# A tile's rows turned by VectorE in 32x32 blocks, from four piecewise loads, in the expert stage of a gated attention and mixture-of-experts block

## The chip, the cores and the metric

The kernel runs on one core of one Trainium2 chip. The metric is the device time of one execution in microseconds (us), as the median of three runs; the profile shows one further execution of the same program, whose own time stands beside its span below. PE is TensorE (PEld its weight loads), DVE is VectorE, ACT is ScalarE, POOL is GpSimd and SP is SyncE, which here only issues DMA transfers.

## What is computed

The block adds a gated cross attention to `x` and then a gated mixture of experts. The change touches the second part alone:

```python
x = x + jnp.tanh(g_xattn[0]) * _L0_xattn_ref(_layernorm(x), ctx_2048, ctx_2048)
x = x + jnp.tanh(g_ffn[0]) * _L0_ffn_ref(_layernorm(x), ...)
# _L0_ffn_ref, for 2048 tokens of H = 512, E = 16 experts of F = 256, TOP_K = 4:
g = jnp.einsum('th,ehf->tef', x, w_gate)
u = jnp.einsum('th,ehf->tef', x, w_up)
act = jax.nn.silu(g) * u * combine[:, :, None]     # combine is zero but for the 4 chosen experts
moe_out = jnp.einsum('tef,efh->th', act, w_down)
out = moe_out + sigmoid(x @ w_sh_expert_gate) * shared   # a shared expert of 1408 columns
```

All of it is in float32. A product of float32 accuracy is made from three PE matmuls: each operand is split into an upper part (rounded to PE's fast format) and a lower part (the rest), and upper x upper, upper x lower and lower x upper are summed.

## The kernel before

The program has an attention part (up to about 450 us) and an expert part. In the expert part each token's row is copied (scattered) to the places of its four experts in `xs_dram`, a DRAM tensor of 79 tiles of 128 rows, sorted by expert. Four chunks of the shared expert run first, then the 79 tiles, then the last two chunks, while the tiles' results are gathered back.

The stage of the 79 tiles is a software pipeline written out by hand: each engine has its own function `tile(i, j)` (with j = i % 2 for the buffer), run for tiles 0 and 1, then in a loop of two tiles a turn, then for the last three. For tile i:

- **SP** loads the 128 rows of 512 floats into `x_rows[j]` with one transfer (`load_rows`, L1025), three tiles ahead, once the buffer's last rows are turned (`xt_done`), and stores a finished tile (`store_rows`, L1029). `x_rows` and `res` are parts of the tensor that the profile calls `stage`.
- **PE** turns the rows, so that the 512 columns lie along the partitions: four 128x128 transposes into PSUM, `xt_ps` (`turn_rows`, L1528), two tiles ahead. `xt_ps` and the product `gu_ps` are both in the tensor that the profile calls `score_ps`.
- **ACT** copies the turned rows to the upper part of `x_split` (`upper_rows`, L1176), and **DVE** subtracts to get the lower part (`lower_rows`, L1409; `xlo_done`).
- **PE** makes gate and up together: 12 matmuls (4 column groups k by 3 terms) of 512 columns into `gu_ps` (`up`, L1547). Which expert's weights it takes is read from a table (`weights_of`, L1533 and L1534), so their place is a register's.
- **ACT** takes the tanh (L1191), **DVE** makes the gated hidden rows in two passes (L1414, L1419; `ehid_done`), **PE** turns them in two transposes (`turn_hidden`, L1559), ACT and DVE split them again (L1199, L1424; `htlo_done`).
- **PE** makes the down product in six matmuls (`down_rows`, L1570), ACT copies it to `res` (`result`, L1182).

On PE the order within `tile(i)` is: table of the next tile, rows of tile i + 2, hidden rows of tile i, gate and up of tile i + 1, down of tile i. On ACT: tanh of i, result of i - 1, upper rows of i + 2, upper hidden rows of i. On DVE: the two hidden passes of i, lower rows of i + 2, lower hidden rows of i. On SP: load of i + 3, then store of i - 1, which waits for its result. All waits are on semaphores, in the order of each engine's queue.

The weights of an expert come in three transfers on POOL's queue (`load_expert`, L122 and L124), column group k holding rows 128 k + p of gate and up on partition p; POOL splits them (L1066, L1068) while the expert before is at work.

## Time and profile before

| what | us |
|---|---|
| median of 3 runs (lowest to highest) | 1276.43 (1275.04 to 1277.37) |
| the profiled execution | 1275.34 |
| its span in the trace | 1273.6 |
| PE busy | 1167.9 (92%) |
| DVE busy | 728.7 (57%) |
| ACT busy | 512.5 (40%) |
| POOL busy | 607.8 (48%) |
| stage of the tiles, first tanh to last | 741.2 to 1126.8 |

The profiled execution took 1.7 us more than its span, for what lies around the span. The mean granted clock of PE is 0.985 of full speed. The busy share is a mean over stages with different limits, so the rows below are taken from the stage of the tiles, apart from three that show how transfers of other shapes run. A DMA share is a mean over the core's 16 DMA engines.

### The profile page before, as it was taken

What the parts mean: (1) busy time and instruction counts of PE and PEld (TensorE: products, weight loads), DVE (VectorE), ACT (ScalarE), POOL (GpSimd) and SP (SyncE); (2) the same over time, 40 slices, a digit from 0 to 9 for tenths busy, and PEclk for the clock granted to TensorE, in tenths of its full rate; (3) what the DMA queues carried; (4) which work ended last, traced back from release to release, by engine and by line L of the source; (5) the groups of instructions that cost most, each with busy time, mean ns of one, the idle gap of its engine ahead of it and who ended that gap; (6) DMA issues with size and microseconds to landing.
All of it is one profiled execution on the core that took longest, in us unless ns stands there. A gap on an engine that the chain in (4) does not pass through costs nothing.

```text
span 1273.6 us, 21793 instructions
## 1 busy us (share of the span) xinstructions
PE 1167.9 (92%) x6020; PEld 777.4 (61%) x6021; DVE 728.7 (57%) x1082; ACT 512.5 (40%) x1056; POOL 607.8 (48%) x603
## 2 busy tenths in 40 slices
PE   2998888888889988999979999999999999999996
PEld 0333333333333335887758777787777777778885
DVE  5788787877877704784234443333333333337877
ACT  1577777767767751111111133333333333321110
POOL 3245544455454235036845336546464563317753
PEclk9999999999999989999979999999999999999998
DMA  9366665665765316955542344544545555423655
GB/s 241 111 176 176 201 179 153 184 181 162 199 165 151 84 42 245 400 183 188 208 173 65 134 131 158 197 160 168 193 155 185 177 170 191 149 75 102 180 165 181
DMA packets 104815, 214.58 MB, mean 168 GB/s; under 512 B 12352, under 2 KB 17472, under 8 KB 104768
## 3 DMA queue, kind: packets, MB, share of 16 engines
q1 hardware_dynamic: 85408, 152.08, 38.8%
q0 software_dynamic: 18016, 61.88, 14.7%
q8 instruction: 25, 0.41, 0.1%
q10 hardware_dynamic: 1344, 0.04, 0.1%
q14 instruction: 22, 0.18, 0.0%
HBM read 117.48 MB, written 91.75 MB: 164 GB/s over the span
## 4 chain that ended last, share of the span: by engine, by line
PE 58%; issue 2%; DVE 1%; DVEq 0%; ACT 0%; another core or an unknown queue 0%
PE score_ps L135 18%; PE score_ps L1547 17%; PE d_ps L1502 9%; PE d_ps L1570 8%; PE score_ps L1528 3%; PE d_ps L1559 1%; PE d_ps L1455 1%; DVE y_all L1349 1%; DVE y_all L1337 0%; DVE hid L1363 0%; DVEq L158 0%; DVE th L1357 0%; PE score_ps L1464 0%; DVE hid L1419 0%; DVE th L1414 0%
## 5 line engine op out<-in xcount | busy, mean ns | idle before, releaser
L659 DVE TENSOR_REDUCE maxima<-score_ps 128x2 f32<-128x1024 f32 x256 | 303.9, 1219 | 89.4 <-PE score_ps L749 76.1
L606 ACT ACTIVATE probs<-sb_ps 128x512 f32<-128x512 f32 x512 | 263.0, 600 | 29.4 <-PE sb_ps L776 29.3
L135 PE MATMUL score_ps<-yn_t,w_split 128*128 128x512 f32 x1056 | 259.2, 402 | 12.0 <-issue 8.7
L135 PEld LDWEIGHTS score_ps<-yn_t,w_split 128*128 128x128 f32 x1056 | 201.8, 192 | 64.2 <-issue 12.5
L1547 PE MATMUL score_ps<-w_split,x_split 128*128 x948 | 236.8, 398 | 0.0
L1547 PEld LDWEIGHTS score_ps<-w_split,x_split 128*128 128x128 f32 x948 | 172.3, 188 | 33.2
L1066 POOL CAST w_split<-w_raw 128x1024 fp32r<-128x1024 f32 x63 | 65.9, 1046 | 250.3 <-POOLq L1136 135.9
L1068 POOL TENSOR_TENSOR w_split<-w_raw,w_split 128x1024 fp32r<-128x1024 f32 x63 | 152.2, 2415 | 5.2
L787 PE MATMUL o_ps<-probs,v_t 128*32 128x512 f32 x1024 | 139.7, 618 | 0.0
L749 PE MATMUL score_ps<-stack 48*128 48x512 f32 x256 | 102.8, 500 | 25.4 <-DMA stack<-q_dram 16.2
L1502 PE MATMUL d_ps<-w_split,h_split 128*128 128x512 f32 x528 | 124.8, 391 | 0.8 <-DVE tables L1324 0.7
L1570 PE MATMUL d_ps<-w_split,h_rows 128*128 x474 | 120.3, 389 | 0.0
L776 PE MATMUL sb_ps<-stack 50*128 50x512 f32 x256 | 101.6, 469 | 13.1 <-ACT probs L606 7.9
L1502 PEld LDWEIGHTS d_ps<-w_split,h_split 128*128 128x128 f32 x528 | 98.8, 188 | 23.4 <-issue 1.3
L1414 DVE SCALAR_TENSOR_TENSOR th<-th,score_ps 128x256 f32<-128x256 f32 x79 | 33.3, 421 | 138.1 <-ACT th L1191 138.1
L1091 POOL DMA_INDIRECT ring<-res_dram,pos x64 | 72.1, 1126 | 81.8 <-DMA res_dram<-stage 41.6
L1409 DVE TENSOR_TENSOR x_split<-score_ps,x_split 128x512 fp32r<-128x512 f32 x79 | 54.6, 692 | 98.1 <-ACT x_split L1176 98.1
L776 PE MATMUL sb_ps<-late_stack 50*128 50x512 f32 x256 | 98.0, 461 | 13.2 <-ACT probs L606 9.7
L749 PE MATMUL score_ps<-late_stack 48*128 48x512 f32 x256 | 103.1, 471 | 0.0
L1570 PEld LDWEIGHTS d_ps<-w_split,h_rows 128*128 128x128 f32 x474 | 89.0, 188 | 18.5
L1161 ACT ACTIVATE h_split<-hid 128x512 fp32r<-128x512 f32 x44 | 27.8, 633 | 177.3 <-DVE hid L1363 159.7
L1191 ACT ACTIVATE th<-score_ps 128x256 f32<-128x256 f32 x79 | 30.4, 385 | 170.9 <-PE score_ps L1547 170.9
(148 smaller groups left out, 1348.7 us busy)
## 6 DMA issues: line engine op xcount, KB each, us to landing
xs_dram<-zero SPq DMA_DIRECT2D x1, 20224.0 KB, 58.8
stage<-xs_dram SPq DMA_DIRECT2D x79, 256.0 KB, 2.7
res_dram<-stage SPq DMA_DIRECT2D x79, 256.0 KB, 2.0
k_dram<-k_hi SPq DMA_DIRECT2D x16, 512.0 KB, 2.9
q_dram<-q_hi SPq DMA_DIRECT2D x16, 512.0 KB, 3.4
w_raw<-in_L_ffn_w_gate_dram POOLq DMA_DIRECT2D x16, 512.0 KB
w_raw<-in_L_ffn_w_up_dram POOLq DMA_DIRECT2D x16, 512.0 KB
w_raw<-in_L_ffn_w_down_dram POOLq DMA_DIRECT2D x16, 512.0 KB
```

The costliest lines, as they stand in the source:

```text
L135: mm = pe.matmul(dst[i], w[:, k, f * P:(f + 1) * P], self.yn_t[:, b, k, t * self.SPAN:(t + 1) * self.SPAN], start=(n == 0), stop=(n == 3 * ...
L606: act.activation(probs[:, c % 2, head(j)[2], :], sb_ps[:, bank_of_score(HG * c + j), :], ACT.Exp, scale=SCALE).then_inc(exp_done, 1)
L659: dve.tensor_reduce(maxima[q % 2][:, :].rearrange("p (h u) -> p u h", u=8)[:, u, :], sa_ps[:, pair_of_unit(q, g, u), :, :], AX_X, ALU.max) ...
L749: mm = pe.matmul(sa_ps[:, pair, hf, :], q_stack[i][rows, u // 4, at:at + P], k_stack[i][rows, u // 4, :], start=True, stop=True)
L776: pe.matmul(sb_ps[:, bank_of_score(e), :], k_stack[s.q][rows, p, c * P:(c + 1) * P], q_stack[s.q][rows, p, :], start=True, stop=True).then ...
L787: mm = pe.matmul(o_ps[32 * j:32 * j + 32, :], v_t[q % 2][:, c, j, :], probs[:, c % 2, j, :], start=(c == 0), stop=(c == KC - 1))
L1066: pool.tensor_copy(hi, raw).then_inc(w_hi_done, 1)
L1068: pool.tensor_tensor(lo, raw, hi.bitcast(F32), ALU.subtract).then_inc(w_lo_done, 1)
L1091: pool.indirect_dma_start(out=ring[i][:, :], out_offset=None, in_=res_dram[:, :], in_offset=bass.IndirectOffsetOnAxis(ap=pos[:, n:n + 1], ...
L1502: mm = pe.matmul(d_ps[i][:, :], h_split[t % 2][:, a, f, i * P:(i + 1) * P], w[:, f, :], start=(n == 0), stop=(n == 3 * c.tiles - 1))
L1547: mm = pe.matmul(gu_ps[j], x_split[j][:, b, k, :], w_split[:, bass.ds(at + (a * 3 * ex.PIECE + k * 2 * FE), 2 * FE)], start=(n == 0), stop ...
L1570: mm = pe.matmul(o_ps[j][:, :], h_rows[j][:, a, f, :], w_split[:, bass.ds(at + (b * 3 * ex.PIECE + 2 * ex.PIECE + f * D), D)], start=(n == ...
```

## The change

Three things change together.

1. *The load.* A tile's 128 rows come in four transfers of 32 rows each. A piece puts the 32 rows' columns 128 q to 128 q + 127 on partitions 32 q to 32 q + 31, so each of its runs is 512 bytes. Its source in DRAM is written as 4 column groups by 32 rows by 128 columns, its destination as 128 partitions by 128 columns.
2. *The turning.* DVE's block transpose turns each 32x32 block in one instruction over 512 columns, from `x_rows` to `xt_ps`. With the layout above, partition p then holds columns 4 p to 4 p + 3, as the four groups c. So the gate and up weights are loaded with rows 4 p + k on partition p, and ACT's and DVE's splitting passes read `xt_ps` with the groups and blocks exchanged (`turned_rows`, `split_rows`). DVE turns the rows of tile i + 2 at the head of its `tile(i)`.
3. *PE's order.* PE's four transposes of the rows are gone. The first quarter (k = 0, three matmuls) of the next tile's gate and up product stands ahead of the transposes of the hidden rows, and the other nine matmuls behind them. For tiles 0 and 1 the turning waits for the last hidden pass of the early chunks, as PE's did.

```diff
     def load_expert(self, eng, e, landed):
...
-                          self.we[i][e].rearrange("(k p) f -> p k f", p=P)).then_inc(landed, 16)
+                          self.we[i][e].rearrange("(p k) f -> p k f", p=P)).then_inc(landed, 16)
...
+    def turned_rows(j):
+        return xt_ps[j].rearrange("p (b c i) -> p c b i", b=4, c=KC)
+
+    def split_rows(j, a):
+        return x_split[j][:, a, :, :].rearrange("p c (b i) -> p c b i", b=4)
...
         def load_rows(i, j):
-            sp.dma_start(x_rows[j][:, :], xs_dram[bass.ds(i * P, P), :]).then_inc(x_loaded[j], 16)
+            for b in range(4):
+                sp.dma_start(x_rows[j][:, b * P:(b + 1) * P],
+                             xs_dram[bass.ds(i * P + 32 * b, 32), :].rearrange("i (q y) -> q i y", q=4)).then_inc(x_loaded[j], 16)
...
-            act.activation(x_split[j][:, 0, :, :].rearrange("p k t -> p (k t)"), xt_ps[j], ACT.Copy).then_inc(xhi_done, 1)
+            act.activation(split_rows(j, 0), turned_rows(j), ACT.Copy).then_inc(xhi_done, 1)
...
+        def turn_rows(i, j):
+            if first_two(i):
+                dve.wait_ge(hid_done, TILES_A)
+            dve.wait_ge(x_loaded[j], 64 * (i // 2) + 64 if isinstance(i, int) else 64 * pair[0] + 128)
+            if not first_two(i):
+                dve.wait_ge(xlo_done, i - 1)
+            dve.transpose(xt_ps[j].rearrange("p (b c i) -> p b c i", b=4, c=KC),
+                          x_rows[j][:, :].rearrange("p (b i c) -> p b c i", b=4, c=KC)).then_inc(xt_done, 1)
...
-            dve.tensor_tensor(x_split[j][:, 1, :, :].rearrange("p k t -> p (k t)"), xt_ps[j],
-                              x_split[j][:, 0, :, :].rearrange("p k t -> p (k t)").bitcast(F32), ALU.subtract).then_inc(xlo_done, 1)
+            dve.tensor_tensor(split_rows(j, 1), turned_rows(j), split_rows(j, 0).bitcast(F32), ALU.subtract).then_inc(xlo_done, 1)
...
         def tile(i, j):                                  # DVE
+            if ahead(i):
+                turn_rows(i + 2, j)
             dve.wait_ge(eth_done, i + 1)
...
         def tile(i, j):                                  # PE
             last = isinstance(i, int) and i == NTILE - 1
-            following = None if last else weights_of(i + 1)
-            if ahead(i):
-                turn_rows(i + 2, j)
+            if not last:
+                following = weights_of(i + 1)
+                up(i + 1, 1 - j, following, (0,))
             turn_hidden(i, j)
             if not last:
-                up(i + 1, 1 - j, following)
+                up(i + 1, 1 - j, following, range(1, KC))
                 down_rows(i, j)
```

On SP, from the staging of the rows to the loop over the tiles, the order before is this (each row a line of the program, an operation, and out<-in with the size written; "ISA" and "REGISTER_ALU" are register operations):

```order
L1020 DMA stage<-yn_dram 128x512 x16
L1025 DMA stage<-xs_dram 128x512 x5
L1029 DMA res_dram<-stage 128x512
L991 UNCONDITIONAL_BRANCH
L991 ISA
L1025 ISA
L1025 DMA stage<-xs_dram 128x512
```

and now:

```order
L1028 DMA stage<-yn_dram 128x512 x16
L1034 DMA stage<-xs_dram 128x1x128 x20
L1039 DMA res_dram<-stage 128x512
L992 UNCONDITIONAL_BRANCH
L992 ISA
L1034 ISA
L1034 DMA stage<-xs_dram 128x1x128
```

Five loads of whole tiles have become twenty pieces, in the same place.

On PE, in the loop, from the second table load of a tile to its first matmul behind the hidden rows' transposes, the order before is:

```order
L1534 ISA
L1534 TENSOR_LOAD tables
L1534 ISA x2
L1528 MATMUL score_ps<-ident,stage 128x128 x4
L1559 MATMUL d_ps<-ident,hid 128x128 x2
L1541 REGISTER_ALU
L1547 ISA
L1547 MATMUL score_ps<-w_split,x_split 128x512
```

and now:

```order
L1555 ISA
L1555 TENSOR_LOAD tables
L1555 ISA x2
L1563 REGISTER_ALU
L1570 ISA
L1570 MATMUL score_ps<-w_split,x_split 128x512
L1570 ISA
L1570 MATMUL score_ps<-w_split,x_split 128x512 x2
L1582 MATMUL d_ps<-ident,hid 128x128 x2
L1570 ISA
```

The four transposes are gone, and three matmuls of gate and up with their register operations stand in their place.

On DVE, for the loop's first tile, the order before is:

```order
L1414 SCALAR_TENSOR_TENSOR th<-th,score_ps 128x256
L1418 REGISTER_ALU
L1419 SCALAR_TENSOR_TENSOR hid<-th,score_ps 128x256
L1408 REGISTER_ALU
L1409 TENSOR_TENSOR x_split<-score_ps,x_split 128x512
L1424 TENSOR_TENSOR h_rows<-d_ps,h_rows 128x256
```

and now:

```order
L1422 ISA
L1423 STREAM_TRANSPOSE score_ps<-stage 128x512
L1436 SCALAR_TENSOR_TENSOR th<-th,score_ps 128x256
L1440 REGISTER_ALU
L1441 SCALAR_TENSOR_TENSOR hid<-th,score_ps 128x256
L1427 REGISTER_ALU
L1428 TENSOR_TENSOR x_split<-score_ps,x_split 128x512
L1446 TENSOR_TENSOR h_rows<-d_ps,h_rows 128x256
```

The block transpose stands ahead of the tile's two hidden passes.

## Rows read from the trace of the kernel before

**Rows 1.** The page's parts 1 and 2: busy us of the engines, DMA rate by slice

```profile
PE 1167.9 (92%) x6020; PEld 777.4 (61%) x6021; DVE 728.7 (57%) x1082; ACT 512.5 (40%) x1056; POOL 607.8 (48%) x603
...
GB/s 241 111 176 176 201 179 153 184 181 162 199 165 151 84 42 245 400 183 188 208 173 65 134 131 158 197 160 168 193 155 185 177 170 191 149 75 102 180 165 181
```

**Rows 2.** The tanh's line: count, ns min/median/max, first and last start in us

```profile
L1191 ACT ACTIVATE th<-score_ps x79: 383/384/386, 741.2 to 1126.8; 128x256 f32<-128x256 f32 x79
```

**Rows 3.** The chain of work, 895 to 912 us: start us, us, what

```profile
900.83 0.63 PE score_ps L1528 x4
901.46 0.22 PE d_ps L1559 x2
901.67 2.77 PE score_ps L1547 x12
904.44 1.36 PE d_ps L1570 x6
905.80 0.44 PE score_ps L1528 x4
...
910.55 0.18 issue
910.73 0.63 PE score_ps L1528 x4
```

**Rows 4.** Waits, 760 to 1100 us: who for whom, us in total, times, longest

```profile
DVE th L1414 <- ACT th L1191: 118.8, 69, 1.8
...
PEld score_ps L1528 <- issue: 22.8, 48, 0.6
```

**Rows 5.** Windows: us, busy us (instructions) by engine, PEclk, DMA share, GB/s

```profile
760.00:1100.00 340.00, 334.75 (x1649) 269.84 (x1648) 127.69 (x274) 124.06 (x275) 185.89 (x135) 1.00 0.51 172
```

**Rows 6.** DMA, 760 to 1100 us: packets, MB, engines' share; issues, KB, landing us

```profile
q1 hardware_dynamic: 19712, 35.89, 30.8%
q0 software_dynamic: 6218, 22.65, 19.7%
...
res_dram<-stage SPq DMA_DIRECT2D x69, 256.0 KB, 2.0
stage<-xs_dram SPq DMA_DIRECT2D x68, 256.0 KB, 2.7
```

**Rows 7.** Timeline, 905 to 911 us: start, us, engine line op [idle before]

```profile
905.92 0.60 ACT L1182 ACTIVATE stage<-d_ps 128x512 f32<-128x512 f32 x1 [1.06 <-PE d_ps L1570]
...
907.65 0.41 DVE L1424 TENSOR_TENSOR h_rows<-d_ps,h_rows 128x256 fp32r<-128x256 f32 x1
...
910.70 0.42 PEld L1528 LDWEIGHTS score_ps<-ident,stage 128*128 128x128 f32 x4 [0.57 <-issue]
```

**Rows 8.** Register operations of gate and up on PE's queue, ns min/median/max

```profile
L1547 PEldq FUSED_REGOPS  x632: 42/46/56, 736.0 to 1124.6; - x158
```

**Rows 9.** Groups of instructions, 760 to 1100 us: busy us, mean ns, idle before

```profile
L1409 DVE TENSOR_TENSOR x_split<-score_ps,x_split 128x512 fp32r<-128x512 f32 x68 | 47.0, 692 | 87.9 <-ACT x_split L1176 87.9
...
L1176 ACT ACTIVATE x_split<-score_ps 128x512 fp32r<-128x512 f32 x69 | 41.1, 596 | 3.4 <-PE score_ps L1528 0.2
...
L1419 DVE SCALAR_TENSOR_TENSOR hid<-th,score_ps 128x256 f32<-128x256 f32 x69 | 29.1, 421 | 5.5
```

**Rows 10.** DMA issues on SP's queue by line: ns min/median/max of the issue

```profile
L1025 SPq DMA_DIRECT2D stage<-xs_dram x79: 327/342/826, 716.9 to 1110.3; - x79
...
L367 SPq DMA_DIRECT2D stack<-max_t x32: 610/647/832, 33.9 to 423.1; - x32
```

**Rows 11.** The page's part 6, two other shapes: issues, KB each, landing us

```profile
stack<-max_t SPq DMA_DIRECT2D x32, 8.0 KB
...
w_raw<-in_L_ffn_w_sh_gate_dram SPq DMA_DIRECT2D x1, 256.0 KB, 3.3
```

**Rows 12.** Windows as in rows 5, over those two transfers

```profile
140.12:140.36 0.24, 0.24 (x4) 0.07 (x8) 0.24 (x2) 0.24 (x1) 0.00 (x0) 1.00 0.12 34
...
450.60:452.10 1.50, 1.05 (x10) 0.34 (x9) 0.00 (x0) 1.50 (x4) 0.00 (x0) 1.00 1.02 307
```

More of the change, by code:

```diff
@@ L1405, in chunk @@
                         add_rows(b, c.unit(t))
+        def turn_rows(i, j):
[6 more added lines that the diff above has]
+                          x_rows[j][:, :].rearrange("p (b i c) -> p b c i", b=4, c=KC)).then_inc(xt_done, 1)
         def lower_rows(i, j):
             dve.wait_ge(xhi_done, i + 1)
-            dve.tensor_tensor(x_split[j][:, 1, :, :].rearrange("p k t -> p (k t)"), xt_ps[j],
-                              x_split[j][:, 0, :, :].rearrange("p k t -> p (k t)").bitcast(F32), ALU.subtract).then_inc(xlo_done, 1)
+            dve.tensor_tensor(split_rows(j, 1), turned_rows(j), split_rows(j, 0).bitcast(F32), ALU.subtract).then_inc(xlo_done, 1)
+        pair = [None]
         def tile(i, j):
+            if ahead(i):
+                turn_rows(i + 2, j)
             dve.wait_ge(eth_done, i + 1)
@@ L1429, in _ @@
         for i in range(2):
+            turn_rows(i, i)
+        for i in range(2):
             lower_rows(i, i)
         accumulate(early[-1], NT - 1)
-        tiles_in_turn(dve, tile)
+        for i in range(2):
+            tile(i, i)
+        with dve.Fori(1, (NTILE - 3) // 2) as r:
+            for j in range(2):
+                pair[0] = r
+                tile(2 * r + j, j)
+        for i in range(NTILE - 3, NTILE):
+            tile(i, i % 2)
         for n, c in enumerate(late):
@@ L1519, in chunk @@
                     down(before, NT - 1)
-        def turn_rows(i, j):
-            pe.wait_ge(x_loaded[j], 16 * (i // 2) + 16 if isinstance(i, int) else 16 * pair[0] + 32)
-            if first_two(i):
-                pe.wait_ge(hid_done, TILES_A)
-            else:
-                pe.wait_ge(xlo_done, i - 1)
-            for k in range(KC):
-                mm = pe.transpose(xt_ps[j][:, k * P:(k + 1) * P], x_rows[j][:, k * P:(k + 1) * P], ident[:, :])
-            mm.then_inc(xt_done, 1)
         def weights_of(i):
@@ L1535, in weights_of, with up @@
             return need, at
-        def up(i, j, weights):
+        def up(i, j, weights, quarters):
             need, at = weights
-            pe.wait_ge(w_lo_done, need)
-            pe.wait_ge(xlo_done, i + 1)
-            if not first_two(i):
-                pe.wait_ge(ehid_done, i - 1)
-            n = 0
-            for k in range(KC):
-                for a, b in ex.TERMS:
+            if 0 in quarters:
+                pe.wait_ge(w_lo_done, need)
+                pe.wait_ge(xlo_done, i + 1)
+                if not first_two(i):
+                    pe.wait_ge(ehid_done, i - 1)
+                else:
+                    pe.wait_ge(hid_done, TILES_A)
+            for k in quarters:
+                for n, (a, b) in enumerate(ex.TERMS):
                     mm = pe.matmul(gu_ps[j], x_split[j][:, b, k, :], w_split[:, bass.ds(at + (a * 3 * ex.PIECE + k * 2 * FE), 2 * FE)],
-                                   start=(n == 0), stop=(n == 3 * KC - 1))
-                    n += 1
-            mm.then_inc(gu_done, 1)
+                                   start=(k == 0 and n == 0), stop=(k == KC - 1 and n == 2))
+            if KC - 1 in quarters:
+                mm.then_inc(gu_done, 1)
         def turn_hidden(i, j):
@@ L1573, in down_rows @@
             mm.then_inc(tile_done, 1)
-        pair = [None]
         def tile(i, j):
             last = isinstance(i, int) and i == NTILE - 1
-            following = None if last else weights_of(i + 1)
-            if ahead(i):
-                turn_rows(i + 2, j)
+            if not last:
+                following = weights_of(i + 1)
+                up(i + 1, 1 - j, following, (0,))
             turn_hidden(i, j)
             if not last:
-                up(i + 1, 1 - j, following)
+                up(i + 1, 1 - j, following, range(1, KC))
                 down_rows(i, j)
@@ L1590, in _ @@
             chunk(c, early[n - 1] if n else None)
-        for i in range(2):
-            turn_rows(i, i)
         down(early[-1], NT - 1)
@@ L1595, in _ @@
         pe.sem_inc(tile_done, 1)
-        up(0, 0, weights_of(0))
+        up(0, 0, weights_of(0), range(KC))
         for i in range(2):
@@ L1600, in _ @@
             for j in range(2):
-                pair[0] = r
                 tile(2 * r + j, j)
```

## The prediction

> **What bounds the kernel now.** I read the page first, then the stage that the change touches. The page [rows 1] says that PE is busy for 92% of the span and DVE for 57%. Of the span's slices only those from about 741 to 1127 us belong to the 79 expert tiles, so I read that stage alone. The first and the last tanh of a tile start at 741.2 and 1126.8 us [rows 2]: 78 periods in 385.6 us, **4.944 us a tile**. The chain of work over two tiles [rows 3] is PE's own at every step: 4 transposes of the rows (0.44 or 0.63 us), 2 of the hidden rows (0.22), 12 matmuls of gate and up (2.77), 6 of down (1.36), and at the loop's head every second tile 0.18 us of "issue". So PE's queue is the bound, and the reader should see that nothing else stands in that chain. The waits of the stage [rows 4] agree: DVE waits 118.8 us for the tanh in 69 tiles, 1.72 us a tile; the waits of PE and its weight loads there are "issue" ahead of the transposes, 22.8 us for the loads.
>
> The DMA side looks idle enough: a mean share of 0.51 over 340 us and 69 tiles [rows 5, 6], in which PE was granted the full clock throughout (1.00). This is 0.51 x 340 / 69 = 2.51 us for each of 16 engines in a tile. Of it SP's queue (q1) has 30.8%, 1.52 us, one half the row loads and one half the stores, as each is 256 KB a tile: 0.76 us each. The weights' queue (q0) has 19.7%, 0.97 us. A load lands 2.7 us after its issue [rows 6].
>
> **The change part by part.** *PE* loses the four transposes, 0.44 us a tile where the loop's head isn't. A quarter of the next tile's gate and up product is pulled ahead of the hidden rows' transposes; these are the same 12 matmuls in another order, so this moves 2.77 / 4 = 0.69 us of cover into the place of the 0.44 us that went. Hence the wait for hid, which PE doesn't have now in the loop, doesn't come back by itself. Taken alone, the sum would be two tiles of 4.97 + 4.93 us (from one loop head to the end of its down product, and from there to the next head, [rows 3]), less 0.63 in the first part. The second part doesn't shrink with PE's work. From the end of down it runs over the result's copy, the upper half, the lower half and htlo, the lower hidden rows (905.92 to 908.06 us), and from there PE's queue reaches the next tile's first weight load at 910.70 [rows 7], 2.64 us later: register operations, the loop's branch, two loads from the table. The change sets two register operations and two waits more in front of that first matmul; at 46 ns for an operation [rows 8] and as much for a wait I call this 0.2 us. That makes 4.34 + 4.93 + 0.2 = 9.47 us, 4.74 a tile.
>
> *DVE* gets one block transpose of 512 columns. No row shows one; the nearest are 692 ns for a 128x512 pass and 421 ns for 256 columns [rows 9], and four passes of 692 would be 2.77. I take 0.69, the row of the same size, with 0.42 and 2.77 as ends. It stands ahead of the gate, where DVE idles 1.72 us a tile now, 1.5 when the tile is 0.2 shorter: hidden at 0.69. (The Trainium skill, "VectorE: DVE Perf Modes", section "The three transpose paths", gives 311 ns for 128x128 in bf16 on VectorE against 390 on TensorE; no run shows either, and the sum doesn't use it.) ACT's and DVE's passes that read the turned rows now step through PSUM in runs of 32; both keep their 512 elements, so I leave them at 0.60 and 0.69 us. If they grew, the chain from result to htlo would grow with them.
>
> *The wait that is added* is DVE's for the row pieces. Behind it in DVE's queue stand the tile's gate, hid, lower half and htlo; PE's transposes of the hidden rows wait for hid, and ACT for those. Now a late load would delay PE's transposes directly, and no wait of theirs for a DMA stands in [rows 4].
>
> *SP* issues four pieces instead of one load. The issue is 0.34 us now; max_t's, whose sides are cut unevenly too, is 0.65 [rows 10]. Four make 2.6 us, and with the store, which I take as a load's 0.34, it is 2.9: under a tile. Nothing else is on SP in this stage, so its queue isn't the bound.
>
> *The transfer* is where I expect the time to go. A piece is 128 runs of 512 B, and its source is stated as 4 column groups of 32 rows. Does the queue still deal it out over 16 engines? The trace has one load whose sides are cut so coarsely: max_t, 16 rows into 2 partitions, 16 runs of 512 B, 8 KB. In the 0.24 us in which it runs the DMA share is 0.12 at 34 GB/s [rows 11, 12], which is 1.9 engines at work: as many as the partitions of the smaller side, not 16. So I take it that a piece of 4 groups runs on 4 engines, and that the four pieces use the same four, for which there is no row. (The Trainium skill says both: "DMA: Bandwidth & Descriptors", section "Why a DMA increments its semaphore by 16 and not by 1", lets a transfer use the largest count up to 16 that divides the outermost size of both sides, and on SP's queue the lowest-numbered engines. By that rule it is 4 here; the max_t row agrees with 2.) Each of the four then carries 64 KB of a tile's rows. For 512 B runs out of HBM the loads of the shared expert's first chunk (128 columns of 4 B to a run) give the speed: 307 GB/s with all engines at work, share 1.02 [rows 12], 19.2 GB/s an engine. 65,536 B / 19.2 = 3.41 us, in place of 0.76. With the store and the weights as before, **0.97 + 0.76 + 3.41 = 5.14 us a tile** on those four, more than PE's 4.74 and more than today's 4.944. No engine runs without a gap, so I take 5.2. Ends: at the best rate of the page, 400 GB/s in one slice [rows 1], 25 GB/s an engine, store and weights (36.9 KB an engine and tile, from 22.65 MB and half of 35.89 MB) take 1.48, the pieces at 19.2 still 3.41: 4.89. And if one issue of 0.65 stands uncovered in each tile, 5.79.
>
> *At the stage's ends* PE's eight first transposes (1.0 us) go, and two passes of DVE come in ahead of four sums into y that PE doesn't wait for: within 1 us, left at nothing. *The weights' rows* are read in another order by as many runs of 1 KB: nothing.
>
> **Sum.** The profiled execution took 1275.3 us (span 1273.6), 1.1 under the median of the three runs. 78 x (5.2 - 4.944) = +20.0, so 1295.3, and against the median **1296 us**.
>
> **Rivals.**
> - *The pieces spread over all 16 engines.* For it: there is no row of this very shape. Against: max_t. Then the load is 0.85 us an engine, PE's 4.74 holds, 78 x (4.74 - 4.944) = -16: **1260**. If the way from htlo to the next head hides too, two tiles take 9.90 (from 900.83 to 910.73, [rows 3]) - 0.63 - 0.44 = 8.83 us, 4.42 a tile: 1236.
> - *Four engines, but they keep up.* If the pieces' runs overlap with the weights' and the stores', the engines need about 4.89 us, and the period is this or today's: 78 x (4.89 - 4.944) = -4, **1272**. It decides below 3.2 us for the pieces.
> - *DVE's transpose is slow.* With all 16 engines, from 1.5 us on it delays the gate; at 2.77 it costs 1.27 a tile, 99 us on top of 1260: **1359**. Against: no pass of DVE here takes more than 1.65 ns a column (421 ns for 256, [rows 9]).
>
> **How the numbers follow.** Four engines as the bound: 0.74, around 1296, from 1280 to 1340. Spread over 16: 0.12. Four that keep up: 0.10. Slow transpose: 0.04. The range leaves out the lower half of the second case and the far end of the first and the last: 1257 to 1330. 0.2% is 2.6 us, about what a measurement of this kernel can tell from no change. Faster by more: the second case and half of the third, 0.17. Within: 0.07. Slower by more: 0.76.
>
> **What would show it.** Right: DVE's longest wait in the stage is its transpose's for the DMA of stage, and PE waits for hid ahead of its two transposes; the pieces land 5 us or more after their issue; PE's clock and its durations are unchanged. The stage's mean DMA share would still read about 0.5, (4 x 5.1 + 12 x 1.9) / 16 / 5.2 = 0.52, as four full engines don't show in a mean of 16. The tanh of the first and the last tile would lie about 406 us apart. Wrong: pieces that land in 2.7 us or so, a DVE that waits for the tanh as now, and a chain with nothing but PE.

## The result, and the profile after

The changed kernel takes 1350.43 us (median of 10 runs, 1340.84 to 1354.15) against 1276.28 us for the kernel before (10 runs on the same chip, 1272.41 to 1278.76). The ratio is **1.058, 95% interval 1.0555 to 1.0606**: 5.8% slower. The prediction said slower, 1296 us, with a range up to 1330; so the sign and the place were as forecast, and the size was not. The profiled execution took 1353.74 us (span 1352.0), 78.4 us more than that of before.

I read the same views in the same order as before. The tanh's line (count, ns min/median/max, first and last start) answers to [rows 2], and the transpose's line stands beside it:

```profile
L1201 ACT ACTIVATE th<-score_ps x79: 383/384/387, 740.4 to 1205.2; 128x256 f32<-128x256 f32 x79
```

```profile
L1423 DVE STREAM_TRANSPOSE score_ps<-stage x79: 1069/1102/1134, 732.9 to 1195.2; 128x512 f32<-128x512 f32 x79
```

The 78 periods now take 464.8 us, 5.96 us a tile where it was 4.944. This stage is 79.2 us longer, which is the whole difference of the two executions. But 5.96 is a mean of two kinds of tile. From the starts of the 79 tanhs, 62 periods are 6 us or shorter and average **4.81**, less than before; the other 16 average **10.40**. In the kernel before no period is over 6 us. So the stage is faster in its quiet stretches, and is stopped 16 times.

The waits of the stage (engine, line, who for whom: us in total, times, longest; 760 to 1160 us) answer to [rows 4]:

```profile
DVE score_ps L1423 <- DMA stage<-xs_dram: 87.9, 39, 6.7
...
PE d_ps L1582 <- DVE hid L1441: 54.1, 16, 5.0
...
PEld d_ps L1582 <- DVE hid L1441: 32.4, 8, 5.2
PEld d_ps L1582 <- issue: 28.7, 8, 5.4
```

DVE's longest wait is its transpose's for the pieces, and PE waits for hid ahead of the hidden rows' transposes: the two signs that the prediction named. One of the 16 long tiles shows how they hang together. First the chain of work (start us, us, what), against [rows 3], which had only PE in it:

```profile
896.47 7.97 DMA stage<-xs_dram
...
904.55 0.10 DVE score_ps L1423
...
905.57 0.42 DVE th L1436
906.00 0.43 DVE hid L1441
...
906.48 0.69 PE d_ps L1582 x2
907.17 3.84 PE score_ps L1570 x9
911.01 2.20 PE d_ps L1593 x6
```

The last piece of a tile lands 7.97 us after its issue at 896.47. Each of the 16 long tiles has such a step in the chain, of 6.8 to 9.5 us. DVE can't transpose before that, so the gate and hid of the tile, behind it in DVE's queue, are late, and PE waits for hid. The timeline (start, us, engine, line, operation, [idle before <- releaser]) shows what stood around it:

```profile
894.47 0.75 POOL L123 DMA_DIRECT2D w_raw<-in_L_ffn_w_up_dram  x1
...
895.21 0.72 POOL L125 DMA_DIRECT2D w_raw<-in_L_ffn_w_down_dram  x1
...
898.21 5.71 SPq L1034 DMA_DIRECT2D stage<-xs_dram  x4
...
904.55 1.11 DVE L1423 STREAM_TRANSPOSE score_ps<-stage 128x512 f32<-128x512 f32 x1 [5.11 <-DMA stage<-xs_dram]
...
906.48 0.69 PE L1582 MATMUL d_ps<-ident,hid 128*128 128x128 f32 x2 [3.60 <-DVE hid L1441]
...
906.75 3.54 PEld L1570 LDWEIGHTS score_ps<-w_split,x_split 128*128 128x128 f32 x9
...
910.38 2.37 PEld L1593 LDWEIGHTS d_ps<-w_split,h_rows 128*128 128x128 f32 x6
...
913.82 1.92 PEld L1570 LDWEIGHTS score_ps<-w_split,x_split 128*128 128x128 f32 x9
```

Two things are to be seen. POOL issued an expert's weights, 1.5 MB, within two microseconds of those pieces. (The four issues that held SP for 5.71 us are the next tile's; the piece that the chain waits for had been issued before them.) And after its wait PE itself is slow: the same nine weight loads take 3.54 us there and 1.92 us in the next tile. The windows (us, busy us of PE, PEld, DVE, ACT, POOL, then PEclk, DMA share, GB/s) say why; the first row is the stage, to hold against [rows 5]:

```profile
760.00:1160.00 400.00, 334.55 (x1316) 254.67 (x1317) 193.81 (x332) 121.30 (x263) 173.57 (x126) 0.89 0.44 142
906.50:913.00 6.50, 6.50 (x17) 5.18 (x18) 2.93 (x5) 0.77 (x2) 6.34 (x5) 0.53 0.21 64
913.50:916.00 2.50, 2.50 (x13) 2.03 (x12) 1.57 (x3) 1.17 (x3) 2.20 (x4) 1.00 0.37 111
```

Behind the wait PE's granted clock is 0.53, about the lower of its two levels (1.2 of 2.4 GHz), and back at 1.00 for the next tile. In the stage of before it was 1.00 throughout.

Last the DMA side around the same tile, 890 to 910 us in 40 slices of half a microsecond (first row: busy share of the 16 DMA engines in tenths):

```profile
DMA  2212222276849999996699662222222962322222
GB/s 66 72 59 79 66 86 80 66 299 225 98 139 410 420 277 290 341 197 153 188 384 344 255 249 102 80 87 95 97 85 86 340 224 86 92 99 84 87 86 86
```

Between the bursts the share stays at two tenths with 60 to 100 GB/s and doesn't rest: four engines of 16 are 0.25, and 80 GB/s over four are 20 GB/s each, next to the 19.2 that the prediction took from [rows 12]. In the last four slices, where late pieces run without a store or weights, it is 84 to 87 GB/s, some 21.5 an engine. The nines are an expert's weights. The lines of the queues and issues (760 to 1160 us; packets, MB, share; and for the store the landing) answer to [rows 6]:

```profile
q1 hardware_dynamic: 44484, 34.60, 26.3%
q0 software_dynamic: 6048, 22.02, 17.7%
...
stage<-xs_dram SPq DMA_DIRECT2D x264, 64.0 KB
res_dram<-stage SPq DMA_DIRECT2D x65, 256.0 KB, 3.2
```

### The profile page after: what moved, and what is told of

The parts are those of the page before. It is cut to its first block, busy times and chain, and to the rows that moved or that the text cites. A ratio compares the mean times of both kernels' runs of the same rounds, so it can differ in the third digit from the quotient of the medians.

```text
span 1352.0 us, 21847 instructions
## 1 busy us (share of the span) xinstructions
PE 1176.8 (87%) x5704; PEld 766.2 (57%) x5705; DVE 811.9 (60%) x1161; ACT 516.0 (38%) x1056; POOL 607.4 (45%) x603
## 4 chain that ended last, share of the span: by engine, by line
PE 41%; DMA 10%; issue 3%; SPq 3%; DVE 3%; ACT 1%; another core or an unknown queue 0%; DVEq 0%; ACTq 0%
PE score_ps L136 17%; DMA stage<-xs_dram 10%; PE score_ps L1570 10%; PE d_ps L1533 8%; PE d_ps L1593 4%; SPq L1034 3%; PE d_ps L1582 1%; DVE score_ps L1423 1%; DVE hid L1441 1%; ACT stage L1192 1%; DVE th L1436 1%; PE d_ps L1486 1%; SPq L1039 1%; DVE y_all L1359 1%
## 5 line engine op out<-in xcount | busy, mean ns | idle before, releaser
L1570 PE MATMUL score_ps<-w_split,x_split 128*128 x948 | 280.8, 438 | 17.5 <-DVE hid L1441 12.0
L1570 PEld LDWEIGHTS score_ps<-w_split,x_split 128*128 128x128 f32 x948 | 186.4, 207 | 73.6 <-issue 40.5
L1423 DVE STREAM_TRANSPOSE score_ps<-stage 128x512 f32<-128x512 f32 x79 | 87.1, 1103 | 102.0 <-DMA stage<-xs_dram 101.2
L1593 PE MATMUL d_ps<-w_split,h_rows 128*128 x474 | 126.1, 403 | 0.0
L1593 PEld LDWEIGHTS d_ps<-w_split,h_rows 128*128 128x128 f32 x474 | 94.8, 200 | 21.8
```

The source lines that it names most:

```text
L1423: dve.transpose(xt_ps[j].rearrange("p (b c i) -> p b c i", b=4, c=KC), x_rows[j][:, :].rearrange("p (b i c) -> p b c i", b=4, c=KC)).then_ ...
L1570: mm = pe.matmul(gu_ps[j], x_split[j][:, b, k, :], w_split[:, bass.ds(at + (a * 3 * ex.PIECE + k * 2 * FE), 2 * FE)], start=(k == 0 and n ...
L1593: mm = pe.matmul(o_ps[j][:, :], h_rows[j][:, a, f, :], w_split[:, bass.ds(at + (b * 3 * ex.PIECE + 2 * ex.PIECE + f * D), D)], start=(n == ...
```

## The experiments

Two theories stood at first. **The mean**: the four engines are simply too slow for a tile's work, all the time. **The burst**: they would do on average, but rows that are issued beside an expert's weights come too late for a lead of two buffers. The table gives for each kernel the ratio to the kernel before with its 95% interval, the mean period of the 79 tiles, the periods over 6 us and their mean; the sections say what each was for.

| kernel | ratio | us a tile | over 6 us |
|---|---|---|---|
| before | 1 | 4.94 | none |
| after | 1.058 (1.0555 to 1.0606) | 5.96 | 16 of 10.4 |
| 1. pieces by columns | 1.0074 (1.0043 to 1.0105) | 5.06 | 9 of 7.0 |
| 2. one whole load | 0.9889 (0.9853 to 0.9926) | 4.81 | none |
| 3. before, with the pieces | 1.0367 (1.0318 to 1.0416) | 5.49 | 16 of 7.7 |
| 4. after, almost no weights | 0.9974 (0.9954 to 0.9994) | 4.96 | 2 of 10.8 |
| 5. columns, weights spaced | 0.9968 (0.9949 to 0.9988) | 4.92 | 3 of 8.1 |
| 6. as 5, load ahead of store | 0.991 (0.988 to 0.9941) | 4.81 | 1 of 6.6 |
| 7. after, weights spaced | 1.0221 (1.0195 to 1.0247) | 5.32 | 13 of 7.2 |
| 8. as 2, contiguous source | 0.989 (0.9867 to 0.9914) | 4.80 | none |
| 9. after, load ahead of store | 1.0107 (1.0059 to 1.0154) | 5.06 | 8 of 6.2 |
| 10. columns, load ahead of store | 0.993 (0.9913 to 0.9947) | 4.79 | none |
| 11. as 6, PE's old order | 0.9937 (0.9917 to 0.9957) | 4.85 | 1 of 6.1 |
| 12. as 10, pause of PE in one | 1.2335 (1.2297 to 1.2372) | 8.81 | 39 of 13.0 |
| 13. as 10, pause of PE in two | 1.1679 (1.1645 to 1.1713) | 7.76 | 60 of 8.4 |

### 1. The pieces cut by columns

```diff
-            for b in range(4):
-                sp.dma_start(x_rows[j][:, b * P:(b + 1) * P],
-                             xs_dram[bass.ds(i * P + 32 * b, 32), :].rearrange("i (q y) -> q i y", q=4)).then_inc(x_loaded[j], 16)
+            for q in range(4):
+                sp.dma_start(x_rows[j][32 * q:32 * q + 32, :].rearrange("r (b y) -> r b y", b=4),
+                             xs_dram[bass.ds(i * P, P), q * P:(q + 1) * P].rearrange("(b r) y -> r b y", b=4)).then_inc(x_loaded[j], 16)
```

The same bytes come to the same places in the same runs of 512 bytes; only the outermost size is now 32 on both sides, where the source's was 4 (and the destination's 128).

> The changed kernel with its four pieces cut the other way: each takes one column group of all 128 rows into 32 partitions, so its outermost size is 32 on both sides; same bytes, same 512-byte runs, same layout, four issues a tile. Theory (a piece of four groups runs on four DMA engines, and once an expert the weights' transfers keep those four busy until the rows come late): no tile takes over 6 us, PE's clock in the stage is 1.00, no wait of DVE for the rows, and the time is that of the tiles between the long ones now, 4.83 us each: 1275 - 9 = 1266 (1252 to 1276). Rival (runs of 512 bytes, four issues or the wait's place on DVE make the rows late, on however many engines): long tiles stay, over 1320.

1287.78 us, ratio 1.0074: of the 5.8% five are gone by this edit alone, so neither the number of transfers nor the runs of 512 bytes cost them. That the edit changes the number of engines can be counted in the packets of SP's queue (packets, MB, share over the whole execution; before, after, number 1):

```profile
q1 hardware_dynamic: 85408, 152.08, 38.8%
q1 hardware_dynamic: 115744, 152.08, 37.1%
q1 hardware_dynamic: 119536, 152.09, 39.7%
```

After has 30,336 packets more than before, as many as 316 pieces have more runs than 79 whole loads. Number 1 has the same runs and 3,792 packets more again, 12 to a piece. That fits one further packet for each engine that takes part: 79 loads of 16 are 316 pieces of 4, and 316 pieces of 16 are 3,792 more. So a piece ran on 4 engines after and on 16 in number 1. Number 1 can't tell the engines from one other thing: the issue of a piece fell too, from 559 to 317 ns. Number 4 can, with issues of 557 ns. SP's line in both kernels (issue ns min/median/max):

```profile
L1034 SPq DMA_DIRECT2D stage<-xs_dram x316: 528/559/3077, 717.1 to 1191.8; - x158
```

```profile
L1034 SPq DMA_DIRECT2D stage<-xs_dram x316: 311/317/885, 718.8 to 1124.7; - x158
...
DMA to landing us min/median/max: 1.8/1.9/7.5
```

The 1266 us that I expected did not come. Nine tiles are still late, each at or next to one that was long after: a piece lands in 1.9 us, but at worst in 7.5. So a burst can hold up rows on 16 engines too, and the theory of the mean alone was not the whole of it.

### 2. One whole load

```diff
-            for b in range(4):
-                sp.dma_start(x_rows[j][:, b * P:(b + 1) * P], ...
+            sp.dma_start(x_rows[j][:, :], xs_dram[bass.ds(i * P, P), :]).then_inc(x_loaded[j], 64)
```

> The changed kernel with the tile's rows loaded whole as before, in one transfer of 128 runs of 2 KB; the blocks that DVE turns then hold other columns, so the values are not the reference's, and all other work is the same. Theory: within 5 us of the kernel with the pieces cut by columns, 1252 to 1276, since DVE's turning (1.10 us) hides ahead of the gate. Rival (DVE's turning or PE's new order costs time itself): over 1280, with DVE as the chain's main engine in the stage.

1266.26 us, 0.9889. With the load of before, the turning on DVE and PE's new order bring 1.1%: this is what the change would be worth if the rows came in time. PE's weight loads then wait ahead of every tile's first quarter, 0.65 us on average, for nothing that the profile shows but their own queue ("issue"; waits, 760 to 1100 us), which fits the prediction's bound, PE's queue from htlo to the next tile:

```profile
PEld score_ps L1568 <- issue: 45.2, 70, 1.1
```

### 3. The kernel before, with the pieces

Of the change only the load's edit is made, with the counts of the waits (64 and not 16 to a tile). PE turns the rows.

> The kernel before with the load alone changed to the four pieces of the change; PE turns the rows as before, so the values are not the reference's. Theory: the pieces alone make the rows late once an expert; PE waits for them at its transposes, and its clock falls after it: 1340 (1315 to 1365). Rival (the new place of the wait on DVE and PE's new order make the kernel sensitive to a load that the old order would take): 1272 to 1285.

1326.2 us, 1.0367. PE's transposes of the rows now wait for the DMA themselves (waits, 760 to 1110 us):

```profile
PEld score_ps L1530 <- DMA stage<-xs_dram: 38.6, 15, 4.0
...
PE score_ps L1530 <- DMA stage<-xs_dram: 32.3, 15, 3.5
```

So the load costs 3.7% without DVE's transpose and without the new order. It has 16 long tiles at the same places, but of 7.7 us and not 10.4. The time lies in the range that I expected, but without the fall of the clock that I had put into it: over these 350 us the granted clock is 0.99.

### 4. After, with almost no weights

```diff
         for i in range(2):
-            eng.dma_start(both[:, :, i * self.FE:(i + 1) * self.FE],
-                          self.we[i][e].rearrange("(p k) f -> p k f", p=P)).then_inc(landed, 16)
+            eng.dma_start(both[:, 0:1, i * self.FE:i * self.FE + 16],
+                          self.we[i][e].rearrange("(p k) f -> p k f", p=P)[:, 0:1, 0:16]).then_inc(landed, 16)
```

The down weights are cut in the same way.

> The changed kernel, its pieces as they are, with the experts' weights left out: each of an expert's three transfers brings 16 columns of one group, so that nothing competes with the pieces but the stores; values are not the reference's. Theory (burst of the weights on the four engines): no tile over 6 us, clock 1.00, 1262 to 1276, the four engines busy 3.35 + 0.76 = 4.1 us of a tile. Rival (pieces on four engines are late by themselves, by their issue on SP or their speed): over 1310.

1276.56 us, 0.9974. The pieces are on four engines as in the changed kernel, and the 16 long tiles are two; those two lie where the weights of the late chunks load, which were left whole. DVE still waits for rows in 59 tiles between 760 and 1110 us, 0.7 us on average, but the other tiles take 4.81 us, so this waiting is hidden. The large loss takes both, four engines and a burst of weights, and the longer issue alone doesn't bring it.

### 5 to 7. The weights spaced out, the load ahead of the store, and both on four engines

In these kernels POOL loads an expert's weights in thirds, each behind the split of a third before it, in place of three transfers at once:

```diff
+                if following is not None:
+                    pool.wait_ge(w_lo_done, 3 * order + i + 1)
+                    ex.load_expert_piece(pool, following - FIRST, i, w_fetched)
```

Number 5 has it with the pieces by columns. Number 6 adds an order on SP in which the load of tile i + 3 no longer stands behind the wait for the store just before it:

```diff
-            if not (isinstance(i, int) and i == 0):
-                store_rows(i - 1, 1 - j)
+            if not (isinstance(i, int) and i < 2):
+                store_rows(i - 2, j)
```

Number 7 is the changed kernel, on its four engines, with the weights spaced alone.

> The kernel with the pieces cut by columns (16 engines), and an expert's weights spaced out: after each third of an expert's split, POOL loads that third of the next expert's (gate and up in two halves, so five transfers instead of three; same bytes, same runs). Theory (the long tiles that were left come from 512-byte runs taking turns with the weights' 4 KB runs while a whole expert's weights are under way): no tile over 6 us, and the time of the kernel with the whole load, 1260 to 1270. Rival (32 runs an engine instead of 8 are late in any company, or the 1.10 us of DVE's turning): long tiles stay, 1280 to 1290.

> The same, and on SP a tile's load stands ahead of the store of the tile before last, where so far a store that waits for its result stood ahead of it. Theory: the lead grows by about 1.5 us, and nothing waits for rows any more: 1258 to 1268, within 4 us of the kernel without this step if spacing has already removed the waits. Rival: the stores are late instead, ACT waits for them ahead of its result copy, over 1275.

> The changed kernel with its pieces on four engines as they are, and the weights spaced out as above. Theory of the mean (the four engines are needed 5.1 to 5.2 us a tile, as forecast): the tiles come at that pace, 78 x (5.18 - 4.944) = +18, 1285 to 1300, with the stalls spread over many tiles. Rival (only the burst matters, and the four engines would keep up with spaced weights): 1262 to 1275, no tile over 6 us. Third (spacing by a split's thirds is too little): long tiles stay and over 1320.

Number 5 came to 1275.41 us, 0.9968, above the 1260 to 1270 expected: rows still came late four times, by up to 4.0 us. Number 6 came to 1268.16, 0.991, with no wait for rows left. Number 7 was meant as the test of the mean. It takes **5.32 us a tile** and 1309.66 us, above the 1285 to 1300 that I expected. DVE now waits 61 times, in nearly every tile, 1.7 us on average and 5.0 at most (waits, 760 to 1110 us):

```profile
DVE score_ps L1431 <- DMA stage<-xs_dram: 102.3, 61, 5.0
```

Thirteen tiles are still over 6 us, so 5.32 holds late rows too and is not the mean work of the four engines, though it lies next to the 5.14 that the prediction summed. Number 9 makes the same transfers in less.

### 8. What the transpose costs

Number 2, but DVE reads 32 neighbouring columns for each block and not every fourth:

```diff
-                          x_rows[j][:, :].rearrange("p (b i c) -> p b c i", b=4, c=KC)).then_inc(xt_done, 1)
+                          x_rows[j][:, :].rearrange("p (b c i) -> p b c i", b=4, c=KC)).then_inc(xt_done, 1)
```

> The kernel with the whole load, where DVE's transpose reads each block's 32 columns side by side instead of every fourth column; other columns are turned, so the values are not the reference's. If the step of 16 bytes makes the transpose take 1.10 us, it takes about 0.69 us here; if blocks of 4-byte values cost that by themselves, it stays at 1.10. Theory for the time: within 4 us of the kernel with the whole load (1266) either way, as the transpose hides. Rival: the shorter transpose lets the gate start earlier, 1250 to 1260.

```profile
L1421 DVE STREAM_TRANSPOSE score_ps<-stage x79: 683/717/727, 746.4 to 1118.3; 128x512 f32<-128x512 f32 x79
```

717 ns, against 1098 in number 2. So the transpose itself is close to the 0.69 us taken, and the source's step of 16 bytes adds 0.38 us. The time is the same, 1267.8 us: the difference lies in DVE's idle time. (The Trainium skill, "SBUF — State Buffer", section "Door 1: The DMA port swizzle", says that the memory has lines of 16 bytes, that an access in the same line runs at full rate and one that crosses to a new line pays. The two runs fit that, 1098 against 717 ns: with this step each float lies in a line of its own.)

### 9 and 10. The lead alone

Number 9 is the changed kernel with only SP's order edited as in number 6; number 10 has the pieces by columns and that order, and the weights in one burst.

> The changed kernel, pieces on four engines and weights in one burst an expert, with only SP's order changed: a tile's load stands ahead of the store of the tile before last. Theory (a burst makes the rows some 7 us late against their issue, and the lead is too short for it): 1 to 2 us more lead take as much off each of the 16 long tiles, and part of the slow-clock stretch behind them: 1305 to 1335. Rival (the four engines are simply full): the lead changes nothing, 1343 to 1355.

> The pieces cut by columns (16 engines) with SP's load ahead of the store, the weights in one burst an expert. Theory: the longest wait for rows there is 3.8 us, the lead covers 1 to 2 us of it, so most of the long tiles go: 1267 to 1278. Rival (without spaced weights the burst still decides): 1284 to 1292.

Number 9 fell much further than I had expected of it, to 1284.91 us. Four engines and whole bursts, and still 60 to 65 us less than the changed kernel (by the ratios and by the times), by an order in which a load is issued earlier. So the rival that the four engines are simply full is refuted. DVE still waits for the pieces, 28 times, but shortly (760 to 1110 us), and the granted clock over the same stretch reads 1.00:

```profile
DVE score_ps L1424 <- DMA stage<-xs_dram: 34.6, 28, 2.7
```

Its mean is 5.06 us a tile, with these waits in it. The four engines do all their transfers in that time, so it bounds their work per tile from above, below the 5.14 that was summed.

Number 10 takes **1265.26 us, 0.993 (0.9913 to 0.9947)**: 16 engines and a longer lead leave no tile over 6 us, and spacing the weights is not needed. It is a little under the 1267 to 1278 that I expected, and faster than both kernels. The gain over before, 0.7%, is 1.1% in number 2; the two are compared with runs of before on different chips, and their own times are 1 us apart.

### 11. PE's order undone

Number 6, with the hidden rows' transposes ahead of all twelve matmuls, as before the change.

> The fastest correct kernel so far (pieces by columns, weights spaced, load ahead of store; 1268) with PE's order as before: the hidden rows' transposes first, then all 12 matmuls of the next tile's gate and up. PE then has 0.44 us less to do between down and those transposes than it had before, and no quarter to put there. Theory: PE waits for hid in each tile, at least 0.3 us more than now, 78 x 0.3 = 23: 1285 to 1300. Rival (PE's queue from htlo to the next tile is the bound either way): 1265 to 1275.

1265.25 us, 0.9937: no difference from number 6 that can be measured, where I had expected some 20 us or more. PE does wait for hid, but shortly (waits, 760 to 1110 us):

```profile
PEld d_ps L1591 <- issue: 24.2, 35, 0.7
PEld d_ps L1591 <- DVE hid L1450: 16.8, 37, 0.6
```

What the quarter ahead saves, 0.04 us a tile (378.3 against 375.5 us for the 78 periods), is within the noise. That fits a bound that stands in both orders, the way from htlo through PE's queue to the next tile; no run shortens that way, so it is argued and not shown.

### 12 and 13. The price of a pause on PE

In the trace of the changed kernel the low clock stands only behind late rows, so the two can't be told apart there. Number 10 has no late tile (DVE waits for rows once in the stage, 1.3 us). Into it I put a pause on PE between the quarter and the hidden rows' transposes, made of loads from the table that nobody uses: ten in every second tile (number 12), or five in every tile (number 13, (5, 5) in the line below).

```diff
+            if ahead(i):
+                for n in range((10, 0)[j]):
+                    pe.value_load(tables[0:1, bass.ds(i, 1)], min_val=0, max_val=1 << 20)
             turn_hidden(i, j)
```

> The kernel with pieces by columns and the load ahead of the store (no wait for rows is left in it, PE at the full clock), with one pause of PE put into every second tile, between the quarter ahead and the hidden rows' transposes: ten more loads from the table, whose values nobody uses. A load and its register operations take about 0.45 us on PE's queue in the trace (0.30 + 0.15), so the pause is 4.5 us, of which some 0.8 lies beside the quarter's own matmuls: PE idles about 3.7 us, as it did for the late rows, but no DMA is late. Thirty-nine such pauses. Theory that the idle time itself brings the clock down: the granted clock behind each pause falls to about half, the nine matmuls behind it take some 3.8 us in place of 2.1, and each pause costs some 2.6 us beyond its own 3.7: 1265 + 39 x 6.3 = about 1510 us. Rival, that the clock fell for another reason (the transfers, or the engines that waited with it): the clock stays at 1.00 and the time is 1265 + 39 x 3.7 = about 1410 us.

> The same loads from the table, five in every tile in place of ten in every second: the pause is 2.25 us, of which PE idles some 1.45, 77 times. Theory: an idle time this short leaves the clock at 1.00, as the shorter waits of the kernel with the load ahead of the store did, and the time is 1265 + 77 x 1.45 = about 1375 us; the difference to the run with the pause in one piece is over 100 us, though the same loads are made (31 us of it for the cover of the quarter's matmuls, which here comes twice as often). Rival: the clock has nothing to do with it and the difference is those 31 us.

1577.65 and 1493.81 us. Both are far above what I wrote down, since a pause of ten loads idles PE for 6.0 us and not 3.7, and one of five for up to 2.9. What they were for is read from the timeline and a window of number 12:

```profile
904.72 0.68 PE L1583 MATMUL d_ps<-ident,hid 128*128 128x128 f32 x2 [6.01 <-issue]
905.05 3.51 PE L1571 MATMUL score_ps<-w_split,x_split 128*128 x9
...
910.61 2.33 PE L1571 MATMUL score_ps<-w_split,x_split 128*128 x9
```

```profile
904.70:908.40 3.70, 3.68 (x12) 3.02 (x12) 1.47 (x2) 0.38 (x1) 3.32 (x3) 0.61 0.00 0
908.40:914.00 5.60, 5.60 (x27) 4.49 (x25) 3.30 (x6) 2.13 (x5) 1.70 (x3) 1.00 0.82 247
```

No row is late, and the nine matmuls behind the pause take 3.51 us in place of 2.33, at a granted clock of 0.61. So the clock falls behind a pause of PE without any late transfer. My expectation for number 13 failed as well: there it also fell, behind most pauses of some 2.8 us, though not behind those of 1.3 or 0.2 (same columns):

```profile
896.28 0.43 PE L1583 MATMUL d_ps<-ident,hid 128*128 128x128 f32 x2 [2.87 <-issue]
896.47 3.59 PE L1571 MATMUL score_ps<-w_split,x_split 128*128 x9
...
903.76 0.41 PE L1583 MATMUL d_ps<-ident,hid 128*128 128x128 f32 x2 [1.31 <-issue]
903.92 2.33 PE L1571 MATMUL score_ps<-w_split,x_split 128*128 x9
```

The price in the changed kernel follows from the groups of instructions of PE (count | busy us, mean ns), of after and then of number 10, which run the same matmuls in the same order:

```profile
L1570 PE MATMUL score_ps<-w_split,x_split 128*128 x948 | 280.8, 438 | 17.5 <-DVE hid L1441 12.0 <-issue 5.1
L1593 PE MATMUL d_ps<-w_split,h_rows 128*128 x474 | 126.1, 403 | 0.0
L1582 PE MATMUL d_ps<-ident,hid 128*128 128x128 f32 x158 | 34.3, 302 | 58.6 <-DVE hid L1441 58.5
```

```profile
L1571 PE MATMUL score_ps<-w_split,x_split 128*128 x948 | 255.3, 407 | 21.0 <-DVE hid L1442 19.0 <-POOL w_split L1079 1.2 <-issue 0.6
L1594 PE MATMUL d_ps<-w_split,h_rows 128*128 x474 | 120.3, 389 | 0.0
L1583 PE MATMUL d_ps<-ident,hid 128*128 128x128 f32 x158 | 30.1, 272 | 0.7 <-DVE hid L1442 0.7
```

441.2 against 405.7 us busy: **35.5 us** of the changed kernel's time is the same work at the lower clock. (The ends of matmuls are modelled in a trace; counted from the starts of the weight loads, some 160 steps of about 0.43 us that are 0.23 at the full clock, it is 32 us.) The same groups hold the wait itself: ahead of the hidden rows' transposes PE idles 58.6 us after and 0.7 us in number 10, and ahead of gate and up 17.5 against 21.0, together 54.4 us more. 54.4 + 35.5 is 89.9, nearly all of the 91 us by which the stage of the tiles is longer after than in number 10 (464.8 against 373.9).

## Why the prediction missed

**What held.** *PE's own term*: 4.74 us a tile was worked out, and the undisturbed tiles take 4.81 (after) and 4.79 (number 10). *Four engines*: the one step that rested on a transfer of another shape, max_t [rows 11, 12], was right: the packets counted in number 1 show it. By the rule of the Trainium skill that the prediction named beside it, 32 on both sides in number 1 should go to 16 engines, and there the loss went. *The wait and who stands behind it*: DVE's for the pieces, and PE's for hid behind it, as listed; that pieces land 5 us or more after their issue is seen in the long tiles alone. *SP's issues*: 559 ns where 0.65 us was taken. The rival of 16 engines gave 1260 us; number 1, which is that case, took 1288 with its late tiles, and numbers 2 and 10, which have none, 1266 and 1265.

**What failed** is the step from "With the store and the weights as before, 0.97 + 0.76 + 3.41 = 5.14 us a tile" to a pace of 5.2 us for every tile, and with it the sentence that PE's clock is unchanged.

1. *A mean was put where there is a burst.* 0.97 us a tile for the weights is right as a mean, but they come as one burst of 1.5 MB per expert, about every fifth tile. On four engines with little time to spare the burst delays a tile's rows to some 8 us, and a lead of two buffers doesn't hold that. So the trace has no pace of 5.2: 62 tiles run at PE's own 4.81, and 16 take 10.40. The forecast of 78 x 5.2 = 406 us has some 32 us of waiting in it against number 10's 373.9; PE waited 54 us longer than there, so **about 23 us** are missing. The evidence was there: [rows 6] give a share over 340 us, and a timeline of the weights' transfers over one expert was not read. That the lead is what a burst overruns is shown by number 9, where earlier loads, on the same engines with the same bursts, bring back 60 to 65 us. The 35 of the clock are among them, since shorter waits leave the clock up.
2. *The clock was left at 1.00.* The prediction says that PE's clock and its durations would be unchanged. A bound that moves to a DMA leaves PE idle, and here it idles 16 times, 3.4 us on average and 5.0 at most by the waits above: **35.5 us** of slower matmuls, by the two groups above, and a cause that number 12 shows on its own. (The Trainium skill, "TensorE: Matmul & The Clock Gate", section "HAM oscillation — how this bites in real kernels", describes just this, a kernel whose waits for a DMA bring the clock to half each time. The trace agrees, 0.53 behind such a wait. The prediction didn't weigh it.)

Together they are 58 of the 59 us by which the stage is longer than forecast (464.8 against 405.6), and the larger part is the clock.

The mean itself was probably summed too high, and this hid part of the miss. At the 21.5 GB/s an engine that late pieces reach, 64 KB take 3.05 us and not 3.41, and the sum is 4.78 us a tile (an estimate, from the slices above and the prediction's other terms); number 9 bounds it at 5.06. PE alone takes 4.79 to 4.81. So it isn't shown that the four engines are slower than PE on average. With 4.78 in the sum the forecast would have had no loss in it, and the loss that came is that of the bursts: in so far the right sign was luck too.

Smaller: the transpose took 1.10 us, not 0.69, inside the ends that were named, and hidden as said (numbers 2 and 8 take the same time). The mean DMA share that was to read 0.5 read 0.44, for the longer stage. Of the rivals, the slow transpose fell with that. Four engines that keep up, which the prediction let decide below 3.2 us for the pieces, is not refuted as a mean: number 4 keeps up without the experts' weights, and number 9, with them, is 1.1% slower than before and still waits behind bursts.

**What stays open.** Why rows in runs of 512 bytes are late even on 16 engines (number 1), and a whole load in runs of 2 KB hardly is (number 2, four waits, 3.1 us together in the stage). The Trainium skill, "DMA: Bandwidth & Descriptors", section "Queues, rings and completion order", says that an engine takes turns between the queues that have work, a packet at a time. By that, a load in few large packets would wait for few of the weights', and one in many small packets for all. The two runs agree with it, and none here changes the packets alone in a burst. The late tiles of number 5 were not followed up either, nor why the same load leaves the clock mostly up in number 3, where PE waits 15 times and up to 4.0 us, and brings it down after.

## What to carry to other kernels

Before a load is re-cut, look at the outermost sizes of both its sides: with 4 on one of them it ran on four DMA engines here and cost 5%, and the same bytes with 32 on both did not. Where a queue comes near its bound, don't add up mean shares, but look at the worst moment, the burst of another queue, and ask whether the lead in buffers covers it; issuing a load ahead of a store that waits was worth 60 to 65 us here. And when a prediction moves the bound from PE to a wait, price PE's clock behind each long wait too.

## What the runs showed of the hardware

- A piece whose source has 4 outermost left 12 packets fewer on SP's queue than one with 32 outermost on both sides, as 4 engines would against 16.
- PE's granted clock fell to about half (0.53, 0.61) after PE had idled 2.9 to 6.0 us, and the slow stretch took in some 15 matmuls behind it; behind 1.3 us it had not fallen. The length of the idle time alone doesn't decide: behind 2.00 us in number 1 (at 833.1 us) the clock read 0.50, and behind 3.55 us after (at 1184.1 us) it read 1.00.
- A transfer's form sets what its issue costs on SP: 559 ns for a piece of 4 groups by 32 rows and 317 for one of 32 by 4, with the same 128 runs of 512 bytes; and some issues of the first form held SP for up to 3.08 us beside a burst.
- DVE's block transpose of 128x512 floats into PSUM takes 0.72 us from neighbouring floats and 1.10 us from every fourth.
- Stores of unchanged form landed later beside pieces on four engines (3.2 us after, 4.5 in number 7 and 4.4 in number 9, against 2.0 before) and not beside pieces on sixteen (2.1 in numbers 1 and 10).
